# Cross attention's entry in a fused Perceiver kernel: values, turns and queries in another order

## The chip, the cores and the metric

The kernel runs on one core of a Trainium2 chip as one program. The metric is its device time in microseconds (us), the median of several executions. The engines are TensorE (PE: matmuls and transposes, called turns here), VectorE (DVE), ScalarE (ACT), GpSimd (POOL) and SyncE (SP, which only issues DMAs). Each works through its own queue in order, and semaphores order them against each other. PSUM, which takes PE's results, has 8 banks of 128 partitions x 512 floats.

## The reference

Two layers on x (2 x 128 x 128) with a context of 2 x 2048 rows of 128. In `reference()`:

```python
x = x + _L0_xattn_ref(_layernorm(x), ctx_1024)
x = x + _L0_attn_ref(_layernorm(x), ...)
x = x + _L0_ffn_ref(_layernorm(x), ...)        # both operands rounded to a block format
x = x + _L1_xattn_ref(_layernorm(x), ctx_1024, ctx_1024, ...)
x = x + _L1_attn_ref(_layernorm(x), ...)
x = x + _L1_ffn_ref(_layernorm(x), ...)
```

The change lies around the fourth line, cross attention with 16 heads of 8, whose softmax runs over the queries:

```python
q = (queries @ Wq + bq).reshape(N, L, H, D)
k = (keys @ Wk + bk).reshape(N, S, H, D)
v = (values @ Wv + bv).reshape(N, S, H, D)
sm = jnp.einsum('nlhd,nshd->nlhs', q, k) / math.sqrt(D)
sm = jax.nn.softmax(sm, axis=1)
attn = jnp.einsum('nlhs,nshd->nlhd', sm, v).reshape(N, L, H * D)
return attn @ Wo + bo
```

The third line rounds its input: 128 x 256 values in blocks of 32, to a six-bit grid. Its result goes through a 128 x 128 projection into x, and x is normalised again for cross attention.

## The kernel before, in words

Everything is written by hand, engine by engine: the order of an engine's work is the order of the calls in its block, and each `wait_ge` names the semaphore count that it needs. No scheduler moves anything.

**Keys and values.** The 4096 context rows of both batches are taken in 8 chunks of 512. For the keys of a chunk, `keys(k)` (L1039) makes them in PSUM, ACT's `k_hi(k)` (L549) writes the rounded high part, PE's `keys_rest(k)` (L1044) subtracts it, and `k_lo_act(k)` (L556) writes the rest; SP stores both to DRAM (L358) and loads them back in another shape, two tiles (a pair) at a time (L367). For the values, `values(k)` (L1050) makes a chunk by four matmuls of 128 columns, each recorded as two passes, and `v_copy(k)` (L561) on ACT moves it from PSUM bank `V_BANK[k]` to SBUF and counts `v_rows_ready`. POOL's `bias_values(k)` (L492) then adds the bias; chunks 4 to 7 get it inside the loop.

**The rounded projection.** DVE rounds the normalised x (`quantise`, L780 to L793, its last instruction writes xn and counts `c_xd_ready`). PE turns the two halves (L1252), ACT copies them to xnT (L641), and PE projects them (L1260) onto the residual (`residual(3, b)`, L1225). DVE takes the variance (L753 to L755), POOL the power (L423), DVE normalises (L766), PE turns again (`norm_T(2)`, L1036), ACT copies (L543), and PE makes the queries of four groups of four heads (L1276).

**The query split and spread.** ACT writes the rounded bias-added half of the odd rows (`queries_high(g)`, L652). DVE forms high or rest part in qsel (L900). Then qsel is spread over four slots, one for each head of the group, by a mask: DVE writes slots 0 and 1 (L905), ACT slot 2 (`spread_queries(g)`, L657), POOL slot 3 (L501). Batch 0 alone is spread so; batch 1 goes by DMA (L393) in pairs 2 to 5 of the loop.

**The loop.** 32 tiles of 128 context rows, four groups of heads each, so 128 steps k. For a step, PE makes scores (`scores(k)`, L1296) in bank k mod 6, DVE takes the maxima over the queries (`maxima(k)`, L911), PE subtracts them (`shift(k)`, L1303), and ACT takes the exponential: one of 512 columns for even k (L680), four of 128 with sums for odd k (L689). Two steps are a unit of ACT, two units a tile. POOL folds the even groups' exponentials twice (L520, L527), DVE sums and inverts them (L916, L929), POOL scales the values by that (L513), and PE applies them three tiles later (`apply`, L1315). PE's order is written out; `AHEAD` is 3:

```python
for k in range(AHEAD):
    scores(k)
values(7)
for t in range(TILES):
    shift(4 * t)
    scores(4 * t + 3)
    shift(4 * t + 1)
    scores_if_any(4 * t + 4)
    if t >= ALAG:
        apply(t - ALAG)
    scores_if_any(4 * t + 5)
    shift(4 * t + 2)
    scores_if_any(4 * t + 6)
    shift(4 * t + 3)
```

A score waits until ACT has read the bank of six steps before. SP, in its pair n = 1, waits for all `v_rows_ready`, then issues six loads of weights for the last layer (L381 to L386), then four query moves (L393), then the keys of pair 3, which are tiles 6 and 7 (L367).

Of the kernel before, what the change touches and what calls it, by code (L numbers as in the profile page):

```python
# [13 lines left out]
T = 128  # L14
# [33 lines left out]
V_BANK = [4, 5, 6, 4, 5, 4, 6, 7]  # L48
K_DVE = 2
XNT_BANKS = [(6, 7), (0, 7), (0, 7), (2, 7), (2, 1)]  # L50
# [7 lines left out]
def perceiver(nc, a, out):  # L58
    with ExitStack() as ctx:
# [200 lines left out]
        d_queries_act_ready = sem("d_queries_act_ready")  # L260
# [65 lines left out]
        def _(sp):  # L326
# [49 lines left out]
            for n in range(TILES // 2):  # L376
                if n >= KPAIRS:
                    load_keys(n)
                if n == 1:
                    sp.wait_ge(v_rows_ready, CHUNKS)  # L380
# [25 lines left out]
        def _(gp):  # L406
# [82 lines left out]
            def bias_values(k):  # L489
                gp.wait_ge(v_rows_ready, k + 1)  # L490
                rows = vx[:, k // 4, 4 * (k % 4):4 * (k % 4) + 4, :]
                nc.gpsimd.tensor_tensor(rows, rows, rowb[:, RB_XV:RB_XV + 1, :].broadcast_to([128, 4, D]),  # L492
                                        ALU.add).then_inc(v_biased_ready, 1)

            bias_values(0)
            layer_norm(3)
            bias_values(1)
# [6 lines left out]
            for k in (2, 3):  # L504
                bias_values(k)

            def scale_values(t):
                gp.wait_ge(d_rsums_ready, t + 1)
                if t % 4 == 0:
                    gp.wait_ge(v_biased_ready, t // 4 + 1)  # L510
# [28 lines left out]
        def _(act):  # L539
# [95 lines left out]
            for k in range(4, CHUNKS):  # L635
                k_hi(k)
                k_lo_act(k - 1)
            k_lo_act(CHUNKS - 1)
            v_copy(0)
            act.wait_ge(c_xdT_psum_ready, 1)  # L640
            nc.scalar.copy(xnT[:, :, :], PS[:, 7, 0:B * T].rearrange("p (b t) -> p b t", b=B)).then_inc(c_xdT_ready, 1)  # L641


            for k in range(1, 3):
                v_copy(k)
# [9 lines left out]
            def spread_queries(g):  # L655
                act.wait_ge(d_q_parts_ready, g + 1)
                nc.scalar.activation(qst[:, 0, g, 2, :], qsel[:, 0, g, :].bitcast(F32),  # L657
                                     ACT.Copy, scale=mask4[:, 2:3]).then_inc(d_queries_act_ready, 1)

            queries_high(0)  # L660
            queries_high(1)
            spread_queries(0)
            queries_high(2)
            spread_queries(1)
            queries_high(3)
            spread_queries(2)
            v_copy(4)
            spread_queries(3)
            for k in range(5, CHUNKS):
                v_copy(k)  # L670
# [23 lines left out]
            for u in range(UNITS):  # L694
                exps(u)
                exps_heads(u)

# [44 lines left out]
        def _(dve):  # L742
# [131 lines left out]
            v.tensor_copy(mT[:, 1, :], PS[:, 4, 0:T]).then_inc(b_maxT_dve_ready, 1)  # L874
            for b in range(B):
# [13 lines left out]
            add_next_bias(2, 1, RB_F)  # L889
            for b in range(B):  # L890
# [624 lines left out]
```

## Time and profile before

| | |
|---|---|
| median of 3 runs | 221.68 us (221.54 to 221.95) |
| the profiled execution | 221.33 us |
| its span, first to last instruction | 219.3 us |
| busy: PE, DVE, ACT, POOL | 209.3, 168.4, 151.9, 118.9 us |
| granted TensorE clock | 1.0 of full in all 40 slices |

Read it as follows. The profiled execution's own time is 2.0 us longer than its span, and a sum made from its rows is made against it, not against the median. Busy times of PE are modelled, since matmuls are pipelined: a row's length is longer than the distance to the next row's start, and that distance is what PE was occupied. The same holds to a lesser degree on ACT and DVE, whose instructions overlap by about 0.1 us. Groups such as x8 merge neighbours of one line.

### The profile page before, as it was taken

The page shows a single profiled execution, that of the slowest core. Times are in us where ns is not written, and L with a number is a line of the kernel's source. Part 1 is how long each engine was busy: PE and PEld are TensorE (multiplying, and loading weights), DVE is VectorE, ACT ScalarE, POOL GpSimd, SP SyncE. Part 2 cuts the span into 40 slices and gives each one's busy share as a digit, 9 for nine tenths or more (in the row PEclk, how much of TensorE's full clock was granted, in tenths as well). Part 3 has the DMA queues.
Part 4 walks back from the last instruction along what each step waited for, and adds up shares of the span by engine and source line. Part 5 has one row for each costly group of instructions (what it writes and reads, how often), then busy time and mean ns, then how long its engine had stood idle before and what let it go on. Part 6 is the DMA issues. An engine that isn't in the chain of part 4 may idle for free.

```text
span 219.3 us, 5251 instructions
## 1 busy us (share of the span) xinstructions
PE 209.3 (95%) x1696; PEld 143.6 (65%) x1696; DVE 168.4 (77%) x387; ACT 151.9 (69%) x684; POOL 118.9 (54%) x173
## 2 busy tenths in 40 slices
PE   7999999999999899999999999999989899999995
PEld 6569962674886456556666566655546479679994
DVE  3385866569469989999999999999985376665664
ACT  2256166529589999999999999999990165333330
POOL 4799038110658688989888777787771240100000
PEclk9999999999999999999999999999999999999999
DMA  5945028916901344497989323330000000000000
GB/s 126 347 116 120 0 63 248 239 33 177 287 19 24 80 134 120 115 220 157 210 171 237 96 72 88 97 96 3 1 4 0 0 3 3 0 0 3 0 0 24
DMA packets 36344, 20.47 MB, mean 93 GB/s; under 512 B 4793, under 2 KB 35166, under 8 KB 36190
## 3 DMA queue, kind: packets, MB, share of 16 engines
q1 hardware_dynamic: 36174, 20.08, 35.5%
q8 instruction: 13, 0.21, 0.4%
q14 instruction: 13, 0.11, 0.2%
q10 hardware_dynamic: 144, 0.07, 0.1%
HBM read 15.55 MB, written 4.33 MB: 91 GB/s over the span
## 4 chain that ended last, share of the span: by engine, by line
PE 46%; POOL 31%; issue 10%; ACT 7%; DMA 2%; DVE 2%; POOLq 0%; SPq 0%; DVEq 0%; ACTq 0%
POOL half L520 15%; POOL quart L527 9%; POOL vs L513 5%; PE PS L1444 4%; PE PS L1445 3%; PE PS L1107 3%; PE PS L1072 3%; PE PS L1459 3%; PE PS L1039 3%; PE PS L1206 3%; ACT arena L689 2%; PE PS L1050 2%; PE PS L1059 2%; DMA cx<-in_ctx_dram 2%; PE PS L1381 2%
## 5 line engine op out<-in xcount | busy, mean ns | idle before, releaser
L911 DVE TENSOR_REDUCE mD<-PS 128x4 fp32r<-128x512 f32 x128 | 82.7, 671 | 3.9 <-PE PS L1296 2.6
L689 ACT ACTIVATE arena<-PS 128x128 f32<-128x128 f32 x256 | 78.4, 464 | 0.0
L689 ACT ACTIVATION_READ_ACCUMULATOR arena<-PS 128x1 f32 x256 | 74.1, 398 | 0.0
L1296 PE MATMUL PS<-qst,kst 128*128 128x512 f32 x128 | 55.3, 434 | 1.6 <-ACT arena L689 1.0
L680 ACT ACTIVATE arena<-PS 128x512 f32<-128x512 f32 x64 | 49.2, 769 | 0.0
L520 POOL TENSOR_TENSOR half<-arena 128x512 f32<-128x512 f32 x31 | 39.7, 1281 | 13.9 <-ACT arena L680 13.7
L1303 PE MATMUL PS<-mD,minus_r 128*128 128x512 f32 x128 | 43.6, 380 | 0.0
L1296 PEld LDWEIGHTS PS<-qst,kst 128*128 128x128 f32 x128 | 23.9, 187 | 24.1 <-issue 9.4
L1315 PE MATMUL PS<-arena,vs 128*32 128x256 f32 x512 | 34.3, 385 | 0.8 <-POOL vs L513 0.8
L1303 PEld LDWEIGHTS PS<-mD,minus_r 128*128 128x128 f32 x128 | 24.0, 188 | 3.5 <-DVE mD L911 0.8
L423 POOL TENSOR_TENSOR rstd<-mv,mhalf 128x1 f32<-128x1 f32 x12 | 6.6, 553 | 31.5 <-DVE mv L755 31.3
L1315 PEld LDWEIGHTS PS<-arena,vs 128*32 128x32 f32 x512 | 13.4, 109 | 14.7 <-issue 7.3
L527 POOL TENSOR_TENSOR quart<-half 128x256 f32<-128x256 f32 x31 | 22.5, 727 | 0.1
L729 ACT ACTIVATE arena<-PS,vcol 128x256 f32<-128x256 f32 (+1 forms) x17 | 7.9, 472 | 14.0 <-PE PS L1445 14.0
L513 POOL TENSOR_TENSOR vs<-big,rz 128x128 f32<-128x128 f32 x32 | 13.0, 407 | 4.6 <-DVE rz L929 1.8
L1008 DVE SCALAR_TENSOR_TENSOR arena<-PS,vcol,arena 128x256 f32<-128x256 f32 (+1 forms) x17 | 8.2, 482 | 8.2 <-ACT arena L729 8.2
L492 POOL TENSOR_TENSOR big<-big,rowb 128x512 f32<-128x512 f32 x8 | 10.2, 1276 | 6.8 <-ACT big L561 6.8
L916 DVE TENSOR_REDUCE z<-quart 128x8 f32<-128x256 f32 x31 | 12.7, 409 | 0.7 <-POOL quart L527 0.7
L543 ACT COPY xnT<-PS 128x128 f32<-128x128 f32 x10 | 2.3, 267 | 11.6 <-PE PS L1036 11.5
L475 POOL TENSOR_TENSOR vm<-v,onesm 128x128 f32<-128x128 f32 x16 | 6.7, 452 | 6.7 <-DVE v L863 3.4
L1444 PE MATMUL PS<-xnT,cxT 128*128 128x256 f32 x32 | 9.8, 387 | 0.0
L1459 PE MATMUL PS<-wd,arena 128*128 128x128 f32 x64 | 9.5, 276 | 0.1
(220 smaller groups left out, 356.0 us busy)
## 6 DMA issues: line engine op xcount, KB each, us to landing
kst<-kscr SPq DMA_DIRECT2D x64, 128.0 KB, 2.8
kscr<-khi SPq DMA_DIRECT2D x8, 256.0 KB, 3.2
kscr<-arena SPq DMA_DIRECT2D x8, 256.0 KB, 3.5
cx<-in_ctx_dram SPq DMA_DIRECT2D x4, 256.0 KB, 4.7
cx<-in_ctx_dram SPq DMA_DIRECT2D x1, 1024.0 KB, 7.4
wxq<-in_L_xattn_Wq_dram SPq DMA_DIRECT2D x4, 64.0 KB, 3.5
qst<-qsel SPq DMA_DIRECT2D x16, 16.0 KB
w<-in_L_attn_qkv_w_dram SPq DMA_DIRECT2D x1, 192.0 KB, 3.1
```

The lines of the kernel that those rows point to most:

```text
L513: nc.gpsimd.tensor_tensor(vs[:, t % TSLOTS, :, :].rearrange("p g (h d) -> p (g h) d", h=GH), vx[:, t // NT, t % NT, :].rearrange("p (h d) ...
L520: nc.gpsimd.tensor_tensor(half[:, t % 2, :, :, :], ex[:, t % TSLOTS, 0:G:2, :, 0:T // 2], ex[:, t % TSLOTS, 0:G:2, :, T // 2:T], ALU.add). ...
L527: nc.gpsimd.tensor_tensor(quart[:, t % TSLOTS, :, :, :], half[:, t % 2, :, :, 0:T // 4], half[:, t % 2, :, :, T // 4:T // 2], ALU.add).the ...
L680: nc.scalar.activation(ex[:, t % TSLOTS, k % G, :, :].rearrange("p h t -> p (h t)"), PS[:, k % SBANKS, :], ACT.Exp, scale=SCALE).then_inc( ...
L689: last = nc.scalar.activation(ex[:, t % TSLOTS, k % G, h, :], PS[:, k % SBANKS, T * h:T * h + T], ACT.Exp, scale=SCALE, accum_out=z[:, t % ...
L911: v.tensor_reduce(mD[:, k % MSLOTS, :], PS[:, k % SBANKS, :].rearrange("p (h t) -> p h t", h=GH), AX.X, ALU.max).then_inc(d_max_ready, 1)
L916: v.tensor_reduce(z[:, t % TSLOTS, 0:G:2, :], quart[:, t % TSLOTS, :, :, :], AX.X, ALU.add).then_inc(d_sums_ready, 1)
L1296: mm(PS[:, k % SBANKS, :], kst[:, t // 2 % KPAIRS, G * (t % 2) + g, :], qst[:, t // NT, g, :, :].rearrange("p h t -> p (h t)"), start=True ...
L1303: mm(PS[:, k % SBANKS, :], minus_r[:, :], mD[:, k % MSLOTS, :, None].broadcast_to([128, GH, T]), start=False, stop=True, skip_group_check= ...
L1315: last = mm(PS[32 * g:32 * g + 32, 6 + t // NT, 2 * T * part:2 * T * part + 2 * T], vs[:, t % TSLOTS, g, :], ex[:, t % TSLOTS, g, 2 * part ...
L1444: mm(PS[0:rows, 2 * (n % 3), 0:B * T], lg_, xf, start=True, stop=True)
L1459: last = mm(PS[:, 6 + b, 0:D], hh[:, n % 3, T * b:T * b + T] if n else hh[0:I, 0, T * b:T * b + T], wd[:, n - 1, :] if n else wds[:, :], s ...
```

## The change

ACT's queue before the loop: the last two key rests go behind the copy of the turned rounded rows, chunk 0 isn't copied by ACT any more, the four spreads are gone, and `v_copy(6)` and `v_copy(7)` stand behind the first and second unit of the loop. DVE: adds the bias to chunk 0 straight out of PSUM, makes `vcol_odd` long before, spreads slots 0 to 2 of the queries, and takes `maxima(0)` and `maxima(1)` between the query splits. POOL: adds no bias to chunk 0 and adds those of 1 and 2 behind the norm. PE: values(0) right behind the keys, in bank 0, then the turns; values(1) to (3) between projection and queries, with the second turn behind values(3); values(4) and (5) in halves around scores(0) and (1); values(6) and (7) inside tiles 0 and 1. SP waits for 7 copies, not 8, as there are now 7.

```diff
@@ -45,9 +45,9 @@
 CHUNKS = B * NT // 4
 K_BANK = [5, 6, 4, 5, 6, 4, 5, 6]
 V_BIAS_TILES = [3, 6, 9, 12]
-V_BANK = [4, 5, 6, 4, 5, 4, 6, 7]
+V_BANK = [0, 1, 4, 5, 6, 7, 6, 7]
 K_DVE = 2
-XNT_BANKS = [(6, 7), (0, 7), (0, 7), (2, 7), (2, 1)]
+XNT_BANKS = [(6, 7), (0, 7), (6, 7), (2, 7), (2, 1)]
 X_BANKS = {2: (2, 3), 3: (2, 3), 4: (6, 4), 5: (3, 7)}
 
 
@@ -257,7 +257,7 @@
         d_q_high_ready = sem("d_q_high_ready")
         d_q_parts_ready = sem("d_q_parts_ready")
         d_queries_dve_ready = sem("d_queries_dve_ready")
-        d_queries_act_ready = sem("d_queries_act_ready")
+        v_first_ready = sem("v_first_ready")
         d_queries_pool_ready = sem("d_queries_pool_ready")
         d_queries_spread = sem("d_queries_spread")
         queries_zeroed = sem("queries_zeroed")
@@ -377,7 +377,7 @@
                 if n >= KPAIRS:
                     load_keys(n)
                 if n == 1:
-                    sp.wait_ge(v_rows_ready, CHUNKS)
+                    sp.wait_ge(v_rows_ready, CHUNKS - 1)
                     sp.dma_start(bd[0:E, :], a["L1_ffn_bd"]).then_inc(ld["moe2"], 16)
                     sp.dma_start(bd[E:2 * E, :], a["L1_ffn_bd"]).then_inc(ld["moe2"], 16)
                     sp.dma_start(wr[:, :], a["L1_ffn_Wr"]).then_inc(ld["moe2"], 16)
@@ -487,27 +487,28 @@
 
             layer_norm(2)
             def bias_values(k):
-                gp.wait_ge(v_rows_ready, k + 1)
+                gp.wait_ge(v_rows_ready, k)
                 rows = vx[:, k // 4, 4 * (k % 4):4 * (k % 4) + 4, :]
                 nc.gpsimd.tensor_tensor(rows, rows, rowb[:, RB_XV:RB_XV + 1, :].broadcast_to([128, 4, D]),
                                         ALU.add).then_inc(v_biased_ready, 1)
 
-            bias_values(0)
             layer_norm(3)
-            bias_values(1)
+            for k in (1, 2):
+                bias_values(k)
 
             for g in range(G):
                 gp.wait_ge(d_q_parts_ready, g + 1)
                 nc.gpsimd.tensor_scalar(qst[:, 0, g, 3, :], qsel[:, 0, g, :].bitcast(F32), mask4[:, 3:4], None,
                                         ALU.mult).then_inc(d_queries_pool_ready, 1)
 
-            for k in (2, 3):
-                bias_values(k)
+            bias_values(3)
 
             def scale_values(t):
                 gp.wait_ge(d_rsums_ready, t + 1)
-                if t % 4 == 0:
-                    gp.wait_ge(v_biased_ready, t // 4 + 1)
+                if t == 0:
+                    gp.wait_ge(v_first_ready, 1)
+                elif t % 4 == 0:
+                    gp.wait_ge(v_biased_ready, t // 4)
                 if t >= TSLOTS:
                     gp.wait_ge(d_applied, t - TSLOTS + 1)
                 nc.gpsimd.tensor_tensor(vs[:, t % TSLOTS, :, :].rearrange("p g (h d) -> p (g h) d", h=GH),
@@ -634,15 +635,16 @@
             nc.scalar.copy(wT[:, 8, :], PS[:, 7, 0:128]).then_inc(wT_ready, 1)
             for k in range(4, CHUNKS):
                 k_hi(k)
-                k_lo_act(k - 1)
-            k_lo_act(CHUNKS - 1)
-            v_copy(0)
+                if k < CHUNKS - 1:
+                    k_lo_act(k - 1)
             act.wait_ge(c_xdT_psum_ready, 1)
             nc.scalar.copy(xnT[:, :, :], PS[:, 7, 0:B * T].rearrange("p (b t) -> p b t", b=B)).then_inc(c_xdT_ready, 1)
-
-
-            for k in range(1, 3):
-                v_copy(k)
+            k_lo_act(CHUNKS - 2)
+            k_lo_act(CHUNKS - 1)
+
+
+            v_copy(1)
+            v_copy(2)
             xnT_copy(2)
             v_copy(3)
             act.wait_ge(consts_dve_ready, 3)
@@ -652,22 +654,10 @@
                 nc.scalar.activation(ehi[:, g, :], PS[:, g, 0:B * T], ACT.Identity, bias=vcol_odd[:, g:g + 1],
                                      scale=oddq[:, 0:1]).then_inc(d_q_high_ready, 1)
 
-            def spread_queries(g):
-                act.wait_ge(d_q_parts_ready, g + 1)
-                nc.scalar.activation(qst[:, 0, g, 2, :], qsel[:, 0, g, :].bitcast(F32),
-                                     ACT.Copy, scale=mask4[:, 2:3]).then_inc(d_queries_act_ready, 1)
-
-            queries_high(0)
-            queries_high(1)
-            spread_queries(0)
-            queries_high(2)
-            spread_queries(1)
-            queries_high(3)
-            spread_queries(2)
+            for g in range(G):
+                queries_high(g)
             v_copy(4)
-            spread_queries(3)
-            for k in range(5, CHUNKS):
-                v_copy(k)
+            v_copy(5)
             for s in k_stored:
                 act.wait_ge(s, 16 * CHUNKS // 2)
 
@@ -694,6 +684,8 @@
             for u in range(UNITS):
                 exps(u)
                 exps_heads(u)
+                if u < 2:
+                    v_copy(6 + u)
 
 
             xnT_copy(3)
@@ -872,6 +864,8 @@
                     b_max(b, g)
             dve.wait_ge(b_maxT_psum_ready, 2)
             v.tensor_copy(mT[:, 1, :], PS[:, 4, 0:T]).then_inc(b_maxT_dve_ready, 1)
+            dve.wait_ge(consts_pool_ready, 3)
+            v.tensor_scalar(vcol_odd[:, :], vcol[:, V_XQ:V_XQ + G], oddq[:, 0:1], None, ALU.mult).then_inc(consts_dve_ready, 1)
             for b in range(B):
                 dve.wait_ge(b_norm_ready, b + 1)
                 link(v.reciprocal(qt[b][:, 0:T], PS[:, 6 - 6 * b, 0:T]))
@@ -887,6 +881,9 @@
             xnf = xn[:, :, :].rearrange("p b d -> p (b d)")
             quantise(xnf, xnf, B * D).then_inc(c_xd_ready, 1)
             add_next_bias(2, 1, RB_F)
+            dve.wait_ge(kv_psum_ready, CHUNKS + 1)
+            v.tensor_tensor(vx[:, 0, 0:4, :], PS[:, V_BANK[0], :].rearrange("p (j d) -> p j d", j=4),
+                            rowb[:, RB_XV:RB_XV + 1, :].broadcast_to([128, 4, D]), ALU.add).then_inc(v_first_ready, 1)
             for b in range(B):
                 residual_variance(3, b)
 
@@ -894,16 +891,16 @@
             layer_norm(3)
             for b in range(B):
                 add_next_bias(3, b, RB_XO)
-            v.tensor_scalar(vcol_odd[:, :], vcol[:, V_XQ:V_XQ + G], oddq[:, 0:1], None, ALU.mult).then_inc(consts_dve_ready, 1)
-            for g in range(G):
+
+            def queries(g):
                 dve.wait_ge(d_q_high_ready, g + 1)
                 v.scalar_tensor_tensor(qsel[:, :, g, :], PS[:, g, 0:B * T].rearrange("p (b t) -> p b t", b=B),
                                        vcol[:, V_XQ + g:V_XQ + g + 1],
                                        ehi[:, g, :].bitcast(F32).rearrange("p (b t) -> p b t", b=B),
                                        ALU.add, ALU.subtract).then_inc(d_q_parts_ready, 1)
                 dve.wait_ge(d_q_parts_ready, g + 1)
-                v.tensor_tensor(qst[:, 0, g, 0:2, :], qsel[:, 0, g:g + 1, :].bitcast(F32).broadcast_to([128, 2, T]),
-                                mask4[:, 0:2, None].broadcast_to([128, 2, T]), ALU.mult).then_inc(d_queries_dve_ready, 1)
+                v.tensor_tensor(qst[:, 0, g, 0:3, :], qsel[:, 0, g:g + 1, :].bitcast(F32).broadcast_to([128, 3, T]),
+                                mask4[:, 0:3, None].broadcast_to([128, 3, T]), ALU.mult).then_inc(d_queries_dve_ready, 1)
             def maxima(k):
                 dve.wait_ge(d_scores_ready, k + 1)
                 if k >= MSLOTS:
@@ -936,8 +933,14 @@
                 v.tensor_tensor(otmp[:, :, :], PS[:, 6 + b, :].rearrange("p (h t) -> p h t", h=GH),
                                 mask4[:, :, None].broadcast_to([128, GH, T]), ALU.mult).then_inc(d_heads_masked, 1)
 
+            queries(0)
+            queries(1)
+            maxima(0)
+            queries(2)
+            maxima(1)
+            queries(3)
             for t in range(TILES):
-                for k in range(4 * t, 4 * t + 3):
+                for k in range(max(4 * t, 2), 4 * t + 3):
                     maxima(k)
                 if t >= SLAG:
                     sums(t - SLAG)
@@ -1243,17 +1246,14 @@
                 pe.wait_ge(k_low_act_ready, k - 4)
                 keys(k)
                 keys_rest(k - 1)
-            pe.wait_ge(k_low_act_ready, 4)
+            residual(3, 0)
             values(0)
-            keys_rest(CHUNKS - 1)
-            residual(3, 0)
             pe.wait_ge(c_xd_ready, 1)
             for b in range(B):
                 last = nc.tensor.transpose(PS[:, 7, T * b:T * b + T], xn[:, b, :], ident[:, :])
             last.then_inc(c_xdT_psum_ready, 1)
-            pe.wait_ge(k_low_act_ready, 5)
-            values(1, (0,))
             residual(3, 1)
+            keys_rest(CHUNKS - 1)
             pe.wait_ge(c_xdT_ready, 1)
             pe.wait_ge(wT_ready, 9)
             for b in range(B):
@@ -1261,32 +1261,29 @@
                    skip_group_check=True).then_inc(proj_psum_ready, 1)
 
 
-            values(1, (1,))
+            values(1)
+            pe.wait_ge(k_low_act_ready, 4)
+            values(2)
             pe.wait_ge(k_low_act_ready, 6)
-            values(2)
+            norm_T(2, (0,))
+            values(3)
+            norm_T(2, (1,))
+            pe.wait_ge(xnT_ready, 6)
+            pe.wait_ge(v_first_ready, 1)
             pe.wait_ge(v_rows_ready, 1)
-            values(3)
-            norm_T(2)
-            pe.wait_ge(v_rows_ready, 2)
-            values(4)
-            pe.wait_ge(xnT_ready, 6)
             for g in range(G):
                 if g == 2:
                     pe.wait_ge(x_bias_ready, 3 * B)
                 mm(PS[:, g, 0:B * T], wxq[:, g, :, :].rearrange("d c r -> d (c r)"), xf, start=True, stop=True).then_inc(d_q_psum_ready, 1)
-            pe.wait_ge(v_rows_ready, 4)
-            values(5)
-            values(6)
 
             def scores(k):
                 t, g = k // G, k % G
                 if k < G:
                     pe.wait_ge(d_queries_dve_ready, g + 1)
-                    pe.wait_ge(d_queries_act_ready, g + 1)
                     pe.wait_ge(d_queries_pool_ready, g + 1)
                     pe.wait_ge(d_q_parts_ready, g + 1)
-                if k == G:
-                    pe.wait_ge(v_rows_ready, 6)
+                if k in (4, 5):
+                    pe.wait_ge(v_rows_ready, k - 2)
                 if t == NT:
                     pe.wait_ge(d_queries_spread, 16 * 16)
                 if k % (2 * G) == 0:
@@ -1307,9 +1304,9 @@
 
                 pe.wait_ge(d_vscaled_ready, t + 1)
                 if t == 0:
+                    pe.wait_ge(v_rows_ready, CHUNKS - 2)
+                if t == NT:
                     pe.wait_ge(v_rows_ready, CHUNKS - 1)
-                if t == NT:
-                    pe.wait_ge(v_rows_ready, CHUNKS)
                 for part in range(2):
                     for g in range(G):
                         last = mm(PS[32 * g:32 * g + 32, 6 + t // NT, 2 * T * part:2 * T * part + 2 * T], vs[:, t % TSLOTS, g, :],
@@ -1327,8 +1324,13 @@
                 last.then_inc(proj_psum_ready, 1)
 
             for k in range(AHEAD):
-                scores(k)
-            values(7)
+                if k < 2:
+                    values(4 + k, (0,))
+                    scores(k)
+                    values(4 + k, (1,))
+                else:
+                    scores(k)
+
             def scores_if_any(k):
                 if k < 2 * UNITS:
                     scores(k)
@@ -1336,6 +1338,9 @@
             for t in range(TILES):
                 shift(4 * t)
                 scores(4 * t + 3)
+                if t < 2:
+                    pe.wait_ge(v_rows_ready, 4 + t)
+                    values(6 + t)
                 shift(4 * t + 1)
                 scores_if_any(4 * t + 4)
                 if t >= ALAG:
```

## Rows read from the trace of the kernel before

**Rows 1.** Page, parts 1 and 5: busy us, share and count; line, operation, tiles, busy, mean ns

```profile
PE 209.3 (95%) x1696; PEld 143.6 (65%) x1696; DVE 168.4 (77%) x387; ACT 151.9 (69%) x684; POOL 118.9 (54%) x173
...
L543 ACT COPY xnT<-PS 128x128 f32<-128x128 f32 x10 | 2.3, 267 | 11.6 <-PE PS L1036 11.5
```

**Rows 2.** Timeline of ACT: start us, length us, line, operation, tiles, count [idle before]

```profile
56.44 0.39 ACT L641 COPY xnT<-PS 128x256 f32<-128x256 f32 x1
...
66.96 0.59 ACT L561 COPY big<-PS 128x512 f32<-128x512 f32 x1 [0.34 <-PE PS L1050]
67.45 0.60 ACT L680 ACTIVATE arena<-PS 128x512 f32<-128x512 f32 x1
67.93 0.28 ACT L689 ACTIVATE arena<-PS 128x128 f32<-128x128 f32 x1
...
76.30 0.85 ACT L680 ACTIVATE arena<-PS 128x512 f32<-128x512 f32 x1
...
162.81 0.84 ACT L680 ACTIVATE arena<-PS 128x512 f32<-128x512 f32 x1
```

**Rows 3.** Waits inside the loop, 67 to 164 us: total us, times, longest us

```profile
PE PS L1296 <- ACT arena L689: 1.0, 2, 0.5
```

**Rows 4.** Timeline of PE and of its weight loader (PEld), entry and tile 5

```profile
53.95 0.97 PEld L1050 LDWEIGHTS PS<-wxv,cxT 128*128 128x128 f32 x8 [0.39 <-ACT arena L556]
...
55.41 0.38 PE L1252 MATMUL PS<-ident,xn 128*128 128x128 f32 x2
...
56.87 0.71 PE L1260 MATMUL PS<-wT,xnT 128*128 128x128 f32 x4 [0.42 <-ACT xnT L641]
57.42 2.40 PE L1050 MATMUL PS<-wxv,cxT 128*128 128x128 f32 x20
59.66 0.51 PE L1036 MATMUL PS<-ident,xn 128*128 128x128 f32 x2
...
60.90 1.89 PE L1276 MATMUL PS<-xnT,wxq 128*128 128x256 f32 x8
...
65.56 0.47 PE L1296 MATMUL PS<-qst,kst 128*128 128x512 f32 x1 [0.39 <-POOL qst L501]
65.88 1.05 PE L1050 MATMUL PS<-wxv,cxT 128*128 128x128 f32 x8
66.68 0.46 PE L1303 MATMUL PS<-mD,minus_r 128*128 128x512 f32 x1
66.98 0.39 PE L1296 MATMUL PS<-qst,kst 128*128 128x512 f32 x1
...
81.85 0.47 PE L1296 MATMUL PS<-qst,kst 128*128 128x512 f32 x1
```

**Rows 5.** Timeline of DVE, entry

```profile
54.35 0.43 DVE L793 TENSOR_TENSOR xn<-qt,qsc 128x256 f32<-128x256 f32 x1
...
59.37 0.41 DVE L766 TENSOR_SCALAR xn<-PS,mv,rstd 128x128 f32<-128x128 f32 x1 [0.20 <-POOL rstd L423]
...
62.19 0.48 DVE L900 SCALAR_TENSOR_TENSOR qsel<-PS,vcol,ehi 128x256 fp32r<-128x256 f32 x1 [1.59 <-ACT ehi L652]
62.71 0.42 DVE L905 TENSOR_TENSOR qst<-qsel,mask 128x256 fp32r<-128x256 f32 x1
63.05 0.48 DVE L900 SCALAR_TENSOR_TENSOR qsel<-PS,vcol,ehi 128x256 fp32r<-128x256 f32 x1
...
65.61 6.86 DVE L911 TENSOR_REDUCE mD<-PS 128x4 fp32r<-128x512 f32 x11
```

**Rows 6.** Timeline of POOL, the query spread

```profile
62.77 3.39 POOL L501 TENSOR_SCALAR qst<-qsel,mask 128x128 fp32r<-128x128 f32 x4 [2.20 <-DVE qsel L900]
```

**Rows 7.** SP's queue in the loop, and the landing of its key loads (L367, 73 to 80 us)

```profile
67.58 0.34 SPq L381 DMA_DIRECT2D bd<-in_L_ffn_bd_dram  x1
...
74.03 2.09 SPq L367 DMA_DIRECT2D kst<-kscr  x4
...
DMA to landing us min/median/max: 2.4/2.6/2.7
```

## The prediction

> **What bounds the kernel now.** I read the page first: TensorE (PE) is busy 95% of the span [rows 1], but the busy shares alone name no bound, because several engines are nearly full in the long cross-attention loop, which fills some 97 of the 219.3 us. So I read ScalarE (ACT) in order of time. Its first exponential starts at 67.45, and the six units up to 76.30 follow at (76.30 - 67.45) / 6 = 1.475 us each with no gap; one unit is one wide exponential and four narrow ones. The other 57 units, to 162.81, take 1.518 us each [rows 2]. So ACT is packed for three tiles, and after that it loses 0.04 us a unit. The list of waits tells which way the dependence runs at the handover: inside the loop, PE's scores wait for ACT to free a PSUM bank, twice, up to 0.5 us [rows 3]. After a stretch in which PE waits for ACT, whatever makes ACT late makes PE and then everything late. A microsecond added to ACT in tiles 0 to 2 is therefore a microsecond at the end, and one taken from ACT's start is one gained. The change must be judged by when ACT gets through its first units.
>
> Ahead of the loop the order is a chain across engines, read from the timelines of PE, VectorE (DVE) and GpSimd (POOL) [rows 4 to 6]: rounding ends, turns, copy of the turned rows, projection, norm, turns, queries, the odd rows' rounded half, the query split, the query spread on POOL, scores, maxima, shift, exponential.
>
> **Part 1: the turns of the rounded rows.** The rounding ends at 54.35 + 0.43 = 54.78 [rows 5], yet the turns start at 55.41, behind values(0), a rest of the keys and a residual [rows 4]. The matrix loader sat idle 0.39 us before values(0) for the copy of a key rest; the new order drops that wait, so PE is free at 53.56. Twenty records of a values chunk take 2.24 us (57.42 to the turns behind them), 0.112 each [rows 4]. Then residual 0.22, values(0) 0.90: 54.68. The turns start at 54.83, held by the rounding, and are done 0.38 later, at 55.21. ACT's copy of them started at 56.44, because a key rest and the values(0) copy stood in its queue [rows 2]; both now stand behind it or are gone. New start 55.25, end 55.64, projection at 55.68 against 56.87: **1.19 us earlier**. DVE's new addition of bias to chunk 0 (512 columns from PSUM, bounded by the 0.62 us of a maximum of that width [rows 5]) runs from 55.0 to 55.7, under this same copy and projection, and costs nothing; if the projection came before 55.3 it would cost the difference. POOL loses one bias addition there, and it wasn't waited for.
>
> **Part 2: to the queries.** The second normalised half ended at 59.37 + 0.41 = 59.78 and comes at 58.59. PE runs values(1) and (2) from 56.23 (0.55 behind the projection, as before) to 58.02, one turn, whose half is ready by then, values(3) to 59.03, and only then the second turn. A single turn takes some 0.27 us (0.38 for two, less one of 0.11), the copy 0.27 [rows 1, 4]. The queries start at 59.65 against 60.90: **1.25 us earlier**; values(4), which stood before them, went behind. The first query split on DVE moves from 62.19 to 60.94.
>
> **Part 3: split, spread and first scores.** ACT's four spreads go. They cost the path nothing before: DVE's own period of 0.86 us a group (62.19 to 63.05) was as long. Their work goes to DVE: three slots instead of two. This width has no row. 256 columns take 0.34 from start to start (62.71 to 63.05), 512 take 6.86 / 11 = 0.62 [rows 5], so 0.14 for 128 more, and a period of 1.00. The bounds are 0.34 (nothing for the third slot) and 0.62. The new order also puts maxima(0) and (1) between the splits. DVE: splits 0 and 1 at 60.94 and 61.94. POOL's spread starts 0.58 after a split and lasts 0.84 (3.39 for four) [rows 6], to 62.36. Scores(0) follow at 62.60, the 0.24 that scores(2) took after POOL's third piece (62.77 + 3 x 0.85 = 65.32, scores at 65.56), and are done at 63.07. Maxima(0) 63.10 to 63.72, split 2 to 64.72, maxima(1) to 65.34, split 3 from 65.34, POOL 65.92 to 66.76, **scores(3) at 67.00 against 66.98** [rows 4]. The 1.25 us are spent: 0.14 a group on the third slot, 1.24 on the two maxima ahead of the last split. Shift(0) does come early, at about 65.7, so the first exponential starts at 66.15 instead of 67.45.
>
> **Part 4: what stands behind scores(3).** PE works in order. In the new loop it issues shift(0), scores(3), values(6), then shift(1). Before, values(7) was over by the time of shift(0). A chunk took 0.80 (65.88 to 66.68) and its start came 0.32 after the scores ahead of it (65.56) [rows 4]. Shift(1): 67.00 + 0.32 + 0.80 = 68.12, done 0.4 later. ACT's second instruction of the loop, the four narrow exponentials, starts at 68.55 against 67.93: **0.62 us later**, with ACT idle for two microseconds before it. Shifts 2 and 3 follow under those exponentials. Values(7) in tile 1 falls in the gaps of PE that ACT's banks made [rows 3], and costs nothing.
>
> **Part 5: two copies inside the loop.** Each takes 0.49 (66.96 to 67.45) [rows 2] on packed ACT: **0.98 later**. Their neighbours ahead of the loop lay in idle time of ACT.
>
> **Sum.** 0.62 + 0.98 = +1.60 us. The profiled execution took 221.33, with 219.3 of span and 2.0 around it; so 222.9 for it, and 223.3 from the median of 221.68, which stands 0.35 higher. The tail isn't edited and moves as a whole. A difference under 0.2% (0.44 us) can't be told from none here.
>
> **SP's queue** waits for the last values copy before six weight loads, which now ends near 72.1 instead of 67.55: 4.56 later. Behind them are four query moves and the keys of tiles 6 and 7, issued from 74.03 to 76.1 and landed by about 78.3 [rows 7]. They land at 82.9; their scores, at 81.85 before [rows 4], are due at 83.45. Hidden, by 0.6.
>
> **Where a rule and the row meet.** POOL's spread takes 0.84 for 128 columns, and its first piece starts at 62.77 while DVE's two-input product runs from 62.71 to 63.13 [rows 5, 6]; piece and product overlap for every group. The Trainium skill, "SBUF — State Buffer", section "Who interferes with whom", says that a DVE instruction with two SBUF inputs holds off a GpSimd instruction that reads SBUF. The rows agree with it as far as they go: the sum without it is 223.3, and with it 223.6, the second case below.
>
> **Rivals.**
> (a) Forecast, 0.50: 223.3.
> (b) POOL is held by DVE's product, 0.20. POOL's piece then ends a fixed time after the product (63.62 against 63.13 for the first [rows 5, 6]), and 0.14 more product is 0.14 more POOL. It counts twice on the path, before scores(0) and before scores(3): +0.28, 223.6.
> (c) Keys late, 0.05: SP's landing slips past 83.5. ACT wants that bank 3.5 us after the scores, and scores, maximum and shift need 1.55, so only a slip above 2 us shows; 224.0 or more.
> (d) Faster, 0.13: the first exponential sets the pace. That holds if scores(3) arrive by about 65.7, so that shift(1) isn't queued behind them. POOL's pieces would have to shrink and the splits not be held by maxima. Then the 1.30 of an earlier first exponential stay, less 0.98: 221.4, and 221.2 if a little more comes. For it: shift(0) is early. Against: the sum of part 3.
> (e) No change, 0.12: PE, not ACT, paces the loop from tile 3, and ACT's 0.04 us stalls, 57 x 0.043 = 2.4 us in all, swallow the delay. PE's scores(3) are on time, so 221.7. For it: PE's 95% [rows 1] and those stalls. Against: PE waits for ACT just before [rows 3], so it is late as well.
>
> The forecast's own range is 222.3 to 224.0: POOL's pieces as short as the 0.42 of DVE's product, twice, and a free third slot make it some 0.95 less, the wide third slot, slower values and (b) 0.7 more. The range of 8 in 10, 221.3 to 224.1, reaches down over (e) to (d). Faster 0.13, same 0.12, slower 0.75.
>
> **What would show it.** Turns near 54.8, queries near 59.7, first split near 60.9, scores(3) near 67.0, shift(1) near 68.1, a gap of two microseconds on ACT between its first wide and first narrow exponential, then a copy after each of the first two units, and unit 2 starting at 72.0 against 70.4. A gap on ACT under 1 us would make (d) right; unit 20 as early as before would make (e) right.

## The result

| | before | after |
|---|---|---|
| median of 6 executions | 221.61 us | 224.44 us (223.37 to 225.95) |
| the profiled execution, its span | 221.33, 219.3 us | 224.04, 221.7 us |
| end of rounding (start of its last instruction) | 54.35 | 53.94 |
| from there to ACT's unit 2 | 16.06 us | 17.98 us |
| from unit 2 to unit 63 | 92.40 us | 93.25 us |

The change makes the kernel slower: ratio 1.0136, 95% interval 1.0110 to 1.0161, or 2.8 us between the medians; 223.3 was forecast, with 224.1 as the upper end. In the two profiles the entry costs 1.92 and the loop behind it 0.85; the rounding ended 0.41 earlier by chance (it lies between 53.94 and 54.72 in the profiles of this study, whatever was edited). Times of the entry are therefore given from the rounding on.

Two things lie outside these profiles. Three of the six executions had a mean granted TensorE clock of 1.0 and took 223.37, 224.04 and 224.27; the other three, at 0.992, took 224.60 to 225.95. So at full clock the median is 224.04, just inside the upper end of the forecast. And an execution takes longer than its span by 2.27 us on average in the changed kernel, by 2.02 in the kernel before (1.96 to 2.09 in 55 executions).

The timeline of PE, for [rows 4] (start us, length us, line, operation, count, idle before):

```profile
54.52 0.38 PE L1253 MATMUL PS<-ident,xn 128*128 128x128 f32 x2
...
55.36 0.71 PE L1260 MATMUL PS<-wT,xnT 128*128 128x128 f32 x4
55.91 1.95 PE L1053 MATMUL PS<-wxv,cxT 128*128 128x128 f32 x16
57.81 0.30 PE L1039 MATMUL PS<-ident,xn 128*128 128x128 f32 x1
57.95 1.06 PE L1053 MATMUL PS<-wxv,cxT 128*128 128x128 f32 x8
58.84 0.27 PE L1039 MATMUL PS<-ident,xn 128*128 128x128 f32 x1
59.47 1.99 PE L1277 MATMUL PS<-xnT,wxq 128*128 128x256 f32 x8 [0.35 <-ACT xnT L544]
...
62.52 0.47 PE L1293 MATMUL PS<-qst,kst 128*128 128x512 f32 x1 [0.62 <-DVE qst L902]
...
65.28 0.47 PE L1293 MATMUL PS<-qst,kst 128*128 128x512 f32 x1 [0.71 <-DVE qst L902]
65.58 0.38 PE L1300 MATMUL PS<-mD,minus_r 128*128 128x512 f32 x1
66.86 0.47 PE L1293 MATMUL PS<-qst,kst 128*128 128x512 f32 x1 [0.90 <-POOL qst L501]
67.18 1.05 PE L1053 MATMUL PS<-wxv,cxT 128*128 128x128 f32 x8
67.98 0.46 PE L1300 MATMUL PS<-mD,minus_r 128*128 128x512 f32 x1
```

Turns, projection and queries are early. Then PE stands still three times for the spread, and the last scores of the first tile (66.86) come when they came before. Values(6) lie between them and shift(1), at 67.98.

DVE and POOL, for [rows 5, 6]:

```profile
63.64 0.47 DVE L897 SCALAR_TENSOR_TENSOR qsel<-PS,vcol,ehi 128x256 fp32r<-128x256 f32 x1
64.15 0.56 DVE L902 TENSOR_TENSOR qst<-qsel,mask 128x384 fp32r<-128x384 f32 x1
64.63 0.68 DVE L908 TENSOR_REDUCE mD<-PS 128x4 fp32r<-128x512 f32 x1
65.23 0.48 DVE L897 SCALAR_TENSOR_TENSOR qsel<-PS,vcol,ehi 128x256 fp32r<-128x256 f32 x1
```

```profile
65.80 0.97 POOL L501 TENSOR_SCALAR qst<-qsel,mask 128x128 fp32r<-128x128 f32 x1 [0.62 <-DVE qsel L897]
```

The last split stands behind maxima(1), and POOL's piece takes 0.97 instead of 0.84. ACT, for [rows 2]:

```profile
66.08 0.60 ACT L670 ACTIVATE arena<-PS 128x512 f32<-128x512 f32 x1 [0.89 <-PE PS L1300]
68.48 0.28 ACT L679 ACTIVATE arena<-PS 128x128 f32<-128x128 f32 x1 [1.81 <-PE PS L1300]
...
69.50 0.60 ACT L562 COPY big<-PS 128x512 f32<-128x512 f32 x1
69.97 0.63 ACT L670 ACTIVATE arena<-PS 128x512 f32<-128x512 f32 x1
...
71.46 0.65 ACT L562 COPY big<-PS 128x512 f32<-128x512 f32 x1
71.92 0.68 ACT L670 ACTIVATE arena<-PS 128x512 f32<-128x512 f32 x1
```

The first exponential is early, the second instruction late by a hole of 1.81, and each copy adds its 0.47. Each of these was forecast, if not in its exact size. What wasn't is in the waits and in SP's queue. Before, for [rows 7]:

```profile
91.39 0.83 SPq L395 DMA_DIRECT2D cxT<-in_L_ffn_Wg_dram  x1
93.94 2.31 SPq L367 DMA_DIRECT2D kst<-kscr  x1
...
97.29 0.45 SPq L367 DMA_DIRECT2D kst<-kscr  x1
```

After:

```profile
PE PS L1293 <- DMA kst<-kscr: 0.8, 1, 0.8
```

```profile
72.13 0.34 SPq L381 DMA_DIRECT2D bd<-in_L_ffn_bd_dram  x1
...
97.39 0.83 SPq L395 DMA_DIRECT2D cxT<-in_L_ffn_Wg_dram  x1
98.26 4.14 SPq L367 DMA_DIRECT2D kst<-kscr  x1
...
103.44 0.45 SPq L367 DMA_DIRECT2D kst<-kscr  x1
```

```profile
108.61 0.50 PE L1293 MATMUL PS<-qst,kst 128*128 128x512 f32 x1 [0.79 <-DMA kst<-kscr]
```

SP's queue starts 4.6 us late and reaches the large weight load (L395) 6.0 us late. The keys of tiles 14 and 15 (pair 7) are four loads. Before, SP stood idle for 1.7 us between L395 and the first of them, until PE's scores let it go on; now the queue is so late that there is no such pause, and the first follows L395 by 0.9 instead of 2.5 us. It then occupies SP for 4.14 us instead of 2.31. The fourth is issued at 103.44 and lands 5.1 us later, at 108.5; before, it was issued at 97.29 and landed after 4.6, at 101.9. PE waited for it until 108.61, and ACT's distance from unit 26 to 27 is 2.57 us, where it was 1.59 before. So 0.98 us is lost in one step, and 0.85 is left of it at unit 63.

### The profile page after: what moved, and what is told of

It reads as the page before. It is cut to its first block, busy times and chain, and to the rows that moved or that the text cites. A ratio compares the mean times of both kernels' runs of the same rounds, so it can differ in the third digit from the quotient of the medians.

```text
span 221.7 us, 5245 instructions
## 1 busy us (share of the span) xinstructions
PE 209.6 (95%) x1696; PEld 143.8 (65%) x1696; DVE 170.1 (77%) x388; ACT 150.3 (68%) x679; POOL 118.2 (53%) x172
## 4 chain that ended last, share of the span: by engine, by line
PE 46%; POOL 31%; issue 9%; ACT 7%; DVE 3%; DMA 2%; POOLq 0%; SPq 0%; DVEq 0%; ACTq 0%
POOL half L521 15%; POOL quart L528 9%; POOL vs L514 5%; PE PS L1449 4%; PE PS L1450 3%; PE PS L1110 3%; PE PS L1075 3%; PE PS L1464 3%; PE PS L1042 3%; PE PS L1209 3%; ACT arena L679 2%; PE PS L1062 2%; PE PS L1053 2%; PE PS L1386 2%; DMA cx<-in_ctx_dram 2%
## 5 line engine op out<-in xcount | busy, mean ns | idle before, releaser
L679 ACT ACTIVATE arena<-PS 128x128 f32<-128x128 f32 x256 | 77.6, 451 | 1.8 <-PE PS L1300 1.8
L679 ACT ACTIVATION_READ_ACCUMULATOR arena<-PS 128x1 f32 x256 | 73.0, 384 | 0.0
L670 ACT ACTIVATE arena<-PS 128x512 f32<-128x512 f32 x64 | 48.5, 758 | 1.6 <-PE PS L1300 1.6
L1449 PE MATMUL PS<-xnT,cxT 128*128 128x256 f32 x32 | 9.8, 387 | 0.0
L1450 PE MATMUL PS<-xnT,cxT 128*128 128x256 f32 x32 | 9.5, 379 | 0.0
```

The lines of the kernel that those rows point to most:

```text
L670: nc.scalar.activation(ex[:, t % TSLOTS, k % G, :, :].rearrange("p h t -> p (h t)"), PS[:, k % SBANKS, :], ACT.Exp, scale=SCALE).then_inc( ...
L679: last = nc.scalar.activation(ex[:, t % TSLOTS, k % G, h, :], PS[:, k % SBANKS, T * h:T * h + T], ACT.Exp, scale=SCALE, accum_out=z[:, t % ...
L1449: mm(PS[0:rows, 2 * (n % 3), 0:B * T], lg_, xf, start=True, stop=True)
L1450: mm(PS[0:rows, 2 * (n % 3), B * T:2 * B * T], lu, xf, start=True, stop=True).then_inc(f_gate_up_ready, 1)
```

## The experiments

Twelve kernels. Eleven were executed five to twelve times, with the kernel before beside them; POOL alone was executed once. "Entry" is the time from the rounding to unit 2, "loop" that from unit 2 to 63, both from the run's profile; the last column is how many executions had a mean granted TensorE clock of 0.992 or less.

| run | ratio (95%) | entry | loop | at 0.992 or less |
|---|---|---|---|---|
| before | | 16.06 | 92.40 | none of 55 |
| the change | 1.0136 (1.0110 to 1.0161) | 17.98 | 93.25 | 3 of 6 |
| SP free | 1.0108 (1.0083 to 1.0132) | 17.99 | 92.64 | 2 of 6 |
| before, SP late | 1.0043 (1.0029 to 1.0057) | 16.13 | 92.38 | none of 6 |
| before, two copies | 1.0035 (1.0023 to 1.0047) | 16.99 | 92.44 | none of 8 |
| values in PE's waits | 1.0003 (0.9991 to 1.0014) | 16.14 | 92.36 | none of 12 |
| the same, SP free | 1.0002 (0.9989 to 1.0014) | 16.14 | 92.37 | none of 12 |
| PE filled | 1.0112 (1.0089 to 1.0136) | 18.00 | 92.83 | none of 6 |
| PE filled, SP free | 1.0105 (1.0085 to 1.0126) | 18.01 | 92.61 | none of 5 |
| queries first | 1.0071 (1.0052 to 1.0090) | 16.93 | 92.95 | none of 6 |
| ACT spreads back | 1.0101 (1.0080 to 1.0123) | 17.83 | 92.90 | none of 6 |
| queries first, values moved | 0.9988 (0.9978 to 0.9999) | 15.70 | 92.38 | none of 11 |
| that, ACT spreads back | **0.9971** (0.9958 to 0.9983) | 15.50 | 92.40 | none of 7 |
| POOL alone | one execution of 228.95 us | 23.63 | 92.77 | 1 of 1 |

**SP free.** In the changed kernel:

```diff
                 if n == 1:
-                    sp.wait_ge(v_rows_ready, CHUNKS - 1)
+                    sp.wait_ge(v_rows_ready, CHUNKS - 3)
...
                 if n == 6:
+                    sp.wait_ge(v_rows_ready, CHUNKS - 1)
```

> The changed kernel, but SyncE no longer holds the six small weight loads, the query moves and the keys behind the last values copy: it waits for five copies there, and for all seven only before it overwrites the context. Theory (two costs): the entry's +1.5 us stays, the +1.0 us of late keys goes; ratio to the kernel before 1.006 to 1.008, no PE wait on keys. Rival (the keys' wait is only seen, and the loop is paced by ScalarE anyhow): ratio stays at 1.012 to 1.015.

No PE wait for keys is left and the loop takes 92.64 instead of 93.25. The ratio falls by 0.003 only, above the expected range: the entry is 1.93, not 1.5 (1.5 was read off absolute times, with the rounding's chance 0.41 in them), and two of the six executions had a lower clock. The four at full clock have a median of 223.5 against 224.04, so 0.5 us is what the freed queue gives there. In the profile the step at unit 27 is gone, but the loop creeps behind by 0.24 instead.

**Before, SP late.** In the kernel before:

```diff
                     sp.wait_ge(v_rows_ready, CHUNKS)
+                    sp.wait_ge(d_exp_ready, 3)
```

> The kernel before, with SyncE alone made late: at the same place it also waits for three wide exponentials, so it goes on some 3.5 us later (about 71.1 instead of 67.6). Theory (SyncE's lateness costs by itself, through keys queued behind the big weight loads): ratio 1.003 to 1.006, PE waits for keys once or twice near the first or second big weight load, at 100 to 115 us. Rival (it costs only together with the new entry): ratio 0.999 to 1.001.

1.0043, as the theory had it: a late SP queue costs some 0.9 us by itself. Where it costs that isn't shown here. The profiled execution was the fastest of its six (221.61 against a median of 222.45), its loop takes 92.38 and shows only three waits of 0.2 of PE's weight loader for keys; the fourth load of pair 7 landed at 106.3, between the 101.9 of the kernel before and the 108.5 of the changed one. That the cost is PE's wait for keys is seen in the changed kernel.

**Before, two copies.** A spare copy of 512 columns on ACT behind each of units 0 and 1, into tiles that aren't in use yet; its results aren't read:

```diff
                 exps_heads(u)
+                if u < 2:
+                    dst = otmp[:, :, :] if u == 0 else qk1[:, :, :]
+                    nc.scalar.copy(dst.rearrange("p a b -> p (a b)"), PS[:, 7, :])
```

> The kernel before, with one spare copy of 512 columns on ScalarE after each of the first two units and nothing else; their results are not used. Theory (ScalarE's lateness in tiles 0 and 1 reaches the end whole): +0.98 us, ratio 1.0044. Rival (PE paces the loop from tile 3 and the stalls of ScalarE take it up): ratio 0.999 to 1.001.

Entry +0.93, loop 92.44 against 92.40, ratio 1.0035, which is 0.5 to 1.0 us, an interval around the theory's 1.0044 and clear of the rival's. ACT's lateness in tiles 0 and 1 reaches the end; the stalls of 0.04 us a unit in the later loop don't take it up.

**Values in PE's waits**, and the same with SP free:

```diff
                 else:
+                    pe.wait_ge(v_rows_ready, 4)
+                    values(6)
                     scores(k)
...
                 shift(4 * t)
+                if t == 0:
+                    pe.wait_ge(v_rows_ready, 5)
+                    values(7)
                 scores(4 * t + 3)
-                if t < 2:
-                    pe.wait_ge(v_rows_ready, 4 + t)
-                    values(6 + t)
                 shift(4 * t + 1)
```

On ACT, `v_copy(6)` goes behind `v_copy(5)` and `v_copy(7)` between the first wide and the first narrow exponentials.

> The changed kernel with values(6) before scores(2) and values(7) between shift(0) and scores(3), where PE waits; their copies go before the first exponential and between it and the narrow ones, where ScalarE waits. Theory: shift(1) comes at 67.2 instead of 68.0 and both copies leave the packed loop, so the entry's +1.5 becomes -0.2 to -0.4; SyncE is released at about 67.5, and the key wait goes too: ratio 0.998 to 0.999. Rival (scores(3) or maxima hold the first units regardless of what stands behind them): ratio 1.003 or more.

> The run with values(6) and (7) in PE's waits, with SyncE also released early. Theory (SyncE was early enough there already): ratio 0.999 to 1.001, as without it. Rival (its 1.3 us later weight loads still cost): 0.002 less than without it.

Both are level with the kernel before; 0.998 to 0.999 had been expected. The entry loses 1.84 us, nearly all that the change had added, by moving two chunks and two copies into holes, and with the earlier copies SP goes on at 67.72, so that the loop takes 92.36. It isn't better than before, as scores(3) still came at 67.08. Its rounding had ended 0.21 later than in the changed kernel's profile, so that is no change. SP free adds nothing here, as its queue was early already.

**PE filled**, alone and with SP free. Spare matmuls into a bank whose contents have been copied out, two passes each, at three places where PE stands still (the expectation says four, the edit has three):

```diff
                     values(4 + k, (0,))
+                    if k == 0:
+                        keep_clock(two, 1)      # 256 columns
                     scores(k)
...
                 else:
+                    keep_clock(two, 1)
                     scores(k)
...
                 shift(4 * t)
+                if t == 0:
+                    keep_clock(three, 1)        # 384 columns
                 scores(4 * t + 3)
```

> The changed kernel with four spare matmul passes pairs put where PE waits: one of 256 columns before scores(0) and one before scores(2), one of 384 before scores(3). Their results are not used. Theory (PE's holes of 0.6, 0.7 and 0.9 us between 61.7 and 66.9 let the granted clock drop in some executions, 3 of 6 at 0.992 with 1.2 us more): no execution below 0.998, ratio 1.009 to 1.011, key wait unchanged. Rival (the lower clock comes from elsewhere, or costs nothing by itself): the same share of executions at 0.992 and a ratio of 1.012 to 1.016.

> Both repairs on the changed kernel: PE's holes filled as in the last one, and SyncE's six small loads released after five value copies. Theory (three costs that add: entry 1.9 us from the same rounding to unit 2, keys 0.4 to 1.0, clock 1.2 in some executions): only the entry is left, ratio 1.007 to 1.009, all executions at full clock. Rival (a fourth cost): 1.010 or more.

None of 11 executions had the lower clock, against 5 of 12 of the two kernels with the same holes unfilled. But the filled kernels ran on another chip than the SP-free one, so the chip is a rival here that wasn't separated. The ratio of the first is 1.0112, a little above the range and with an interval that overlaps that of the change. With both repairs 1.0105 is left, 2.3 us, where 1.007 to 1.009 was expected. The entry explains 1.95, the loop another 0.2 (92.61 against 92.40, and 92.64 in the SP-free run, both without a key wait), and a last 0.2 lies outside the span (2.24 against 2.02). In both runs the loop's 0.2 builds up slowly, 0.10 by unit 26 and the rest behind it; the changed kernel itself has only 0.03 at unit 26. What makes it, or the time outside the span, isn't known.

**Queries first.** Splits 2 and 3 go ahead of `maxima(0)` and `maxima(1)` on DVE.

```diff
             queries(1)
-            maxima(0)
             queries(2)
-            maxima(1)
             queries(3)
+            maxima(0)
+            maxima(1)
```

> The changed kernel with DVE's four query splits ahead of maxima(0) and (1). Theory (the two maxima hold the last split and so scores(3), with values(6) behind it): scores(3) at 65.7 to 65.9 instead of 66.9, the first narrow exponential at 67.4 instead of 68.5, rounding to unit 2 in 16.9 us instead of 18.0; SyncE goes on 1 us earlier and PE has smaller holes, so ratio 1.004 to 1.008. Rival (scores(3) wait for POOL and PE's order anyhow): rounding to unit 2 stays above 17.6.

Entry 16.93, as expected: 1.05 us of the change's cost is the place of two maxima. Keys still come late (loop 92.95).

**POOL alone.** DVE's product also waits for `d_queries_pool_ready`, g + 1. One execution.

> The changed kernel, but DVE's product for slots 0 to 2 waits until POOL has written slot 3 of the same group. A look at one duration. Theory (POOL is held while DVE's two-input product of 0.56 us runs, and is then done 0.45 later): POOL's piece takes 0.45 to 0.5 instead of 0.97. Rival (this instruction simply takes that long on POOL): 0.83 to 0.97.

```profile
65.75 0.60 POOL L501 TENSOR_SCALAR qst<-qsel,mask 128x128 fp32r<-128x128 f32 x1 [1.75 <-DVE qsel L897]
```

0.60 to 0.62 without a product beside it, 0.83 beside one of 0.42, 0.97 beside one of 0.56. So POOL's record is longer beside a product, the more the wider it is; but at most 0.35 of the 0.97 is holding, and the instruction alone takes longer than the expected 0.5. The Trainium skill, "SBUF — State Buffer", section "Who interferes with whom", has a DVE instruction with two SBUF inputs holding off a GpSimd one that reads SBUF; these three durations agree in direction. Of the 0.97, 0.50 us lay beside the product (65.80 to 66.30), and the record grew by 0.35.

This run also shows the clock inside a profile. Busy time by stretch (PE, PEld, DVE, ACT, POOL, then granted clock, DMA share, GB/s):

```profile
66.00:68.00 2.00, 0.71 (x2) 0.30 (x2) 1.55 (x3) 0.38 (x2) 0.35 (x1) 1.00 0.00 0
68.00:70.00 2.00, 0.00 (x0) 0.00 (x0) 1.20 (x2) 0.49 (x1) 1.83 (x2) 0.84 0.00 0
70.00:72.00 2.00, 1.60 (x6) 1.51 (x7) 1.64 (x3) 0.00 (x0) 0.00 (x0) 0.50 0.00 0
72.00:74.00 2.00, 2.00 (x9) 1.72 (x8) 0.20 (x1) 0.63 (x5) 0.00 (x0) 0.50 0.00 0
74.00:76.00 2.00, 2.00 (x6) 1.63 (x5) 1.77 (x3) 1.99 (x10) 0.43 (x1) 0.50 0.00 0
```

PE did 0.71 us of work in two, then none; the clock fell to 0.50, which is 1.2 GHz, for the first tile's work. PE had stood idle for 2.62 us there, longer than in any hole of the changed kernel:

```profile
70.40 0.80 PE L1294 MATMUL PS<-qst,kst 128*128 128x512 f32 x1 [2.62 <-DVE qst L903]
```

**ACT spreads back.** Slot 2 is written by ACT again, DVE's product is two slots wide.

> The changed kernel with slot 2 of the query spread back on ScalarE, and DVE's product two slots wide. Theory (the third slot costs 0.14 on DVE in the path and 0.14 on POOL twice, since POOL is held by the product): POOL's piece 0.84 instead of 0.97, scores(3) some 0.4 earlier, rounding to unit 2 in 17.5 to 17.7 us instead of 18.0, ratio 0.002 below that of the changed kernel. Rival (ScalarE's spreads hold its copies, or the third slot is free): 17.9 or more.

POOL's piece is 0.83 again, as the theory had it, but the entry gains only 0.15, not 0.3 to 0.5. The reason is in the starts: scores(0) follow the first split by 1.64 us here (61.52 to 63.16) and by 1.66 in the changed kernel (60.86 to 62.52), and scores(2) followed theirs by 1.66 in the kernel before. A recorded length of POOL that grows by 0.14 moved no start of PE. What is gained is one 0.14 on DVE, between maxima(0) and the last split. The ratio, 1.0101, is 0.0035 below that of the changed kernel where 0.002 was expected, with intervals that overlap; here no execution had the lower clock, and the time outside the span is 2.06 instead of 2.27 us. It is 2.04 to 2.06 in both kernels with ACT's spreads put back, and 2.18 to 2.27 on average in the others with a new entry, but for the single execution of POOL alone, which has 1.85; why isn't known.

**The two that beat the kernel before.** Queries first; values(6) before scores(2), its copy before the loop; values(7) behind shift(3), its copy behind unit 1; SP free. The second has the ACT spreads as well.

```diff
                 shift(4 * t + 3)
+                if t == 0:
+                    pe.wait_ge(v_rows_ready, 5)
+                    values(7)
```

> Queries first; values(6) before scores(2), its copy before the loop; values(7) behind shift(3), its copy behind unit 1; SyncE released early. Theory (the entry's costs are the maxima ahead of the last split, values(6) ahead of shift(1) and one copy): first narrow exponential at 66.9, rounding to unit 2 in 15.6 to 15.9 us against 16.06 in the kernel before, ratio 0.998 to 1.000. Rival (POOL's pieces of 0.97 in a row hold scores(3) beyond 66): 16.3 or more, ratio above 1.001.

> As the last one, with slot 2 back on ScalarE. Theory: DVE's splits 0.86 apart and POOL's pieces 0.84, scores(3) near 65.4, rounding to unit 2 in 15.1 to 15.5 us, ratio 0.995 to 0.998. Rival (ScalarE, with four spreads and three copies ahead of its first exponential, becomes the hold): no better than the last one.

```profile
65.78 0.38 PE L1315 MATMUL PS<-mD,minus_r 128*128 128x512 f32 x1
65.99 0.39 PE L1308 MATMUL PS<-qst,kst 128*128 128x512 f32 x1
66.22 0.38 PE L1315 MATMUL PS<-mD,minus_r 128*128 128x512 f32 x1
```

```profile
66.27 0.60 ACT L684 ACTIVATE arena<-PS 128x512 f32<-128x512 f32 x1
66.77 0.27 ACT L693 ACTIVATE arena<-PS 128x128 f32<-128x128 f32 x1
```

In the second, shift(0), scores(3) and shift(1) follow within 0.44 us, and ACT goes from its wide to its narrow exponentials with no hole. Median 220.81 us, 0.56 us less entry than before. Against the forecast entries (15.6 to 15.9, and 15.1 to 15.5) they came to 15.70 and 15.50. In the second, scores(3) came at 65.99, 0.6 later than expected. The medians of the two differ by 0.43 us, of which 0.20 is entry and 0.20 lies outside the span; their intervals just overlap.

## Why the prediction was wrong

The sign, the place and the largest terms were right; the size was too small, because one step failed, two terms were mis-sized and one cost was not thought of.

- **Turns of the rounded rows.** Forecast 1.19 us earlier; from the rounding on, the projection came at 1.42 instead of 2.52, so 1.10.
- **To the queries.** The mis-sized term of the entry. Forecast 1.25 earlier, measured 1.02 (5.53 against 6.55), and 0.92 at the first split. The 16 value records took 1.90, not 1.79, and the query chain behind them 0.1 more.
- **Split, spread, scores(3).** From first split to scores(3) 6.06 us were forecast and 6.00 measured: the third slot makes the period 1.00, maxima(0) starts 2.17 after the first split (2.16). POOL's pieces are recorded longer, as in rival (b), but PE follows the recorded end by 0.1 instead of 0.24, and the split by 1.63 to 1.66 as before. So (b) has the length right and the price wrong: its 0.28 didn't come.
- **Behind scores(3).** 1.12 to shift(1), forecast and measured. The narrow exponentials came 0.96 late instead of 0.62, by the 0.33 of the second point.
- **Two copies.** 0.98 forecast, 0.96 measured. Two copies alone in the kernel before gave 0.93 of entry, an unchanged loop and 0.8 us (0.5 to 1.0) in all, which rules out rival (e). Rival (d) fell with scores(3) at 66.86.
- **SP's queue: the step that failed.** The text says "Hidden, by 0.6", for the keys of tiles 6 and 7, and stops there, so the queue's lateness stands in the sum at nothing. That pair did come in time. But a queue that is 4.6 us late stays late, and four pairs on the keys follow a large weight load by 0.9 instead of 2.5 us. That place shows in all 14 profiles: with 0.9 us between the two issues the first key load landed after 7.1 to 7.5 us (six profiles), with 1.3 after 6.8, with 2.5 (before) after 5.8, with 3.4 after 4.8, with 4.0 (SP free) after 4.0. The loop lost 0.98 us in that step, and 0.85 is left at its end. Rival (c) named late keys and put 0.05 on it, at the wrong pair. The late SP queue alone, in the kernel before, gave a ratio of 1.0043, and freeing it took 0.6 us off the changed kernel's loop.
- **Outside the span.** The other mis-sized term. The sum takes the 2.0 us around the span of the kernel before as they were. They became 2.27, in the profiled execution 2.3; the cause is open.
- **PE's holes: not thought of.** Half of the changed kernel's executions had a granted clock of 0.992, and these were the three slowest: 224.60 to 225.95, against 223.37 to 224.27. The median at full clock is 0.4 us lower. With the holes filled it didn't occur. That the holes are the cause is supported (5 of 12 against none of 11, and the fall seen in the POOL-alone run behind a longer one), not shown: no profile of the changed kernel itself has it, the chip wasn't held the same, and the run with ACT spreads back has holes of 0.59 to 0.77 and full clock.

The profile adds up: 1.92 for the entry, 0.85 for the loop, less 0.41 for the early rounding, is 2.36 of the 2.4 in spans. The two executions differ by 2.71; the other 0.3 lies outside the spans. Some 0.2 us of the loop in the two SP-free runs of the changed entry, and those 0.3, stay open.

## What to carry to other kernels

Follow a late queue to its last user, not to its first: a slack of 0.6 us at the next transfer says nothing about the one that will stand behind a large load some 20 us on. When work is moved in between two instructions of an in-order engine, look which other engine waits for the second one; here 0.8 us of values in front of shift(1) and two maxima in front of the last split cost more than all the early turns had won. And a hole that a reordering opens is a place for the very work that was moved: the same two chunks, put in PE's waits, with copies early enough to free SP, brought the kernel back to level. With the splits first, values(7) behind the first tile and SP free it came to 0.9988, and with ACT's spreads back as well to 0.9971.

## What the runs showed that was not expected

POOL's 128-column instruction takes 0.60 to 0.62 us alone, 0.83 beside a two-slot product of DVE and 0.97 beside a three-slot one. The mean granted TensorE clock was 0.991 or 0.992 in 5 of 12 executions of the two kernels with unfilled PE holes of 0.6, 0.7 and 0.9 us within five, which took some 1.3 us more than the other seven; it was so in none of 55 executions of the kernel before. Where in those executions the clock fell isn't recorded. In the POOL-alone run it fell from 1.00 to 0.50 where PE, after 0.71 us of work in two, stood idle for 2.62. And a key load on SP's queue landed after 7.1 to 7.5 us where it was issued 0.9 us behind the large weight load, after 5.8 at 2.5 us behind it and after 4.0 at 4.0.
